# Two queues that load and store their own row groups, VK copied ahead of the late statistics, and statistics in chunks of 10 and 6

### What does this kernel compute?

```python
xn = (x - m) / sqrt(var + 1e-5)              # 32 groups of 16 channels
q = einsum('bcn,dc->bdn', xn, Wq) + bq       # D = 64
k = einsum('bcn,dc->bdn', xn, Wk) + bk
v = einsum('bcn,oc->bon', xn, Wv) + bv
vk = einsum('bcn,bdn->bcd', v, k)
out = einsum('bcd,bdn->bcn', vk, q)
y = gamma * out + xn + x
```

### Which lines change?

SyncE now stores and loads row groups 0 and 1 of each part, ScalarE row groups 2 and 3. A load waits on the semaphore of its own row group's store instead of the four stores of the part. Before, ScalarE's queue issued all stores and SyncE's all loads, except in the first and the last image. VectorE copies VK ahead of the statistics of the last two tiles instead of the last one. The statistics batches have 10 and 6 tiles; in the second half of an image VectorE takes 2, 3, 3 and 2 tiles of the next image's statistics in its four slots instead of 2, 2, 2 and 3. The product of the mean comes behind two projections instead of ahead of them. The transfer of bv_all is issued earlier, and VectorE waits for the small inputs later. ScalarE writes k_rows ahead of ksum_all. The output of tile 14 comes behind the transposes of k.

```diff
-    BATCH = 8
-    BATCHES = G // BATCH
+    BOUNDS = (0, 10, G)
+    BATCHES = len(BOUNDS) - 1
...
-        s_y = [sem(f"s_y{g}") for g in range(PARTS)]
+        s_y = [[sem(f"s_y{g}_{r}") for r in range(R)] for g in range(PARTS)]
...
+        def load_part(eng, p, c, r):
+
+            at_least(eng, s_y[c][r], (p - 1) * 16)
+            eng.dma_start(part(p, c, r), rows(x_v, p, c, r)).then_inc(s_x[p % 2][c], 16)
+
+        def store_part(eng, p, c, r):
+            eng.dma_start(rows(out_v, p, c, r), part(p, c, r)).then_inc(s_y[c][r], 16)
...
# SyncE
-            for p in range(1, IMAGES - 1):
+            for p in range(IMAGES):
                 for c in range(PARTS):
-                    sp.wait_ge(s_y[c], p * R * 16)
-                    load(p + 1, c, (0, 2, 1, 3))
+                    results_done(sp, p, c)
+                    for r in (0, 1):
+                        store_part(sp, p, c, r)
+                    if p + 2 < IMAGES:
+                        for r in (0, 1):
+                            load_part(sp, p + 2, c, r)
...
# ScalarE
-            def store(p, c, groups):
+            def store(p, c):
                 results_done(act, p, c)
-                for r in groups:
-                    act.dma_start(rows(out_v, p, c, r), part(p, c, r)).then_inc(s_y[c], 16)
+                for r in (2, 3):
+                    store_part(act, p, c, r)
+
+            def load(p, c):
+                if 1 < p < IMAGES:
+                    for r in (2, 3):
+                        load_part(act, p, c, r)
...
                 if not first:
                     vk_copies(p - 1)
+                    load(p, PARTS - 1)
                 if not tail:
                     mean_taken(p, 1)
+                if stores:
+                    store(p - 1, 0)
+                if not tail:
                     variance_taken(p, 1)
-                if stores:
-                    store(p - 1, 0, (2, 0, 3, 1))
-                if not tail:
                     shifts_taken(p)
                 if stores:
-                    store(p - 1, 1, (2, 0, 3, 1))
+                    load(p + 1, 0)
+                    store(p - 1, 1)
                 if not tail:
                     bias_taken(p)
-                    ksum_taken(p)
                     k_out(p, 0, 0)
                     k_out(p, 0, 1)
+                    ksum_taken(p)
                     kT_taken(p, 0, 0)
                 if stores:
-                    store(p - 1, 2, (2, 0, 3, 1))
+                    load(p + 1, 1)
+                    store(p - 1, 2)
...
+                    for g in range(SLOTS0 + 2, SLOTS0 + 8, 2):
+                        take_out(p - 1, g)
+                        load(p + 1, g // PART - 2)
+                        store(p - 1, g // PART - 1)
...
+                    load(p + 1, PARTS - 3)
+                    store(p - 1, PARTS - 2)
...
                     q_out(p)
                 if stores:
-                    store(p - 1, PARTS - 1, (2, 0, 3, 1))
+                    load(p + 1, PARTS - 2)
+                    store(p - 1, PARTS - 1)
...
# TensorE
-                        if u == 0:
-                            mean_product(p, 1)
-                        if u == 1:
-                            variance_product(p, 1)
...
                         for g in range(EARLY + 2 * u, EARLY + 2 * u + 2):
                             project(p, 0, g)
+                        if u == 0:
+                            mean_product(p, 1)
+                        if u == 1:
+                            variance_product(p, 1)
...
-                    if not first:
+                    if not first and v < FOURS - 1:
                         output(p - 1, SLOTS0 + 2 + 2 * v)
                 if not tail:
                     transpose_k(p, 1, 0)
+                if not first:
+                    output(p - 1, G - 2)
...
# VectorE
-            dve.wait_ge(s_small, 4 * 16)
...
-                    for g in range(LEFT + 1, G - 1):
+                    for g in range(LEFT + 1, G - 2):
                         statistics(p, g)
                 if not first:
                     vk_copies(p - 1)
                 if not tail:
-                    statistics(p, G - 1)
+                    for g in range(G - 2, G):
+                        statistics(p, g)
...
+                taken = 0
                 for v in range(FOURS):
                     if not first:
                         result(p - 1, SLOTS0 + 1 + 2 * v)
                     if p + 1 < IMAGES:
-                        statistics(p + 1, 2 * v)
-                    if not first:
+                        statistics(p + 1, taken)
+                        taken += 1
+                    if not first and v < FOURS - 1:
                         result(p - 1, SLOTS0 + 2 + 2 * v)
                     if not tail:
                         transpose_ahead(p, XTS + 2 * v)
                         transpose_ahead(p, XTS + 2 * v + 1)
                     if p + 1 < IMAGES:
-                        statistics(p + 1, 2 * v + 1)
-                        if v == FOURS - 1:
-                            statistics(p + 1, G // 2)
+                        for _ in range(1 if v in (0, FOURS - 1) else 2):
+                            statistics(p + 1, taken)
+                            taken += 1
+                if not first:
+                    result(p - 1, G - 2)
```

More of the change, by code:

```diff
@@ L88, in bass_groupnorm_linear_attention @@
         kmean = sb("kmean", [P, 1])
-        minus_half = sb("minus_half", [P, BATCH])
+        minus_half = sb("minus_half", [P, G])
         bn = sb("bn", [P, G, HALVES, 6])
@@ L196, in batch, with width @@
         def batch(b):
-            return slice(b * BATCH, (b + 1) * BATCH)
+            return slice(BOUNDS[b], BOUNDS[b + 1])
+        def width(b):
+            return BOUNDS[b + 1] - BOUNDS[b]
         def out_banks(p, g):
@@ L237, in _ @@
             sp.dma_start(W_nat[D:P, :], Wk).then_inc(s_weights, 16)
-            def load(p, c, groups):
-                for r in groups:
-                    sp.dma_start(part(p, c, r), rows(x_v, p, c, r)).then_inc(s_x[p % 2][c], 16)
             for c in range(PARTS):
-                load(0, c, (0, 1))
+                for r in (0, 1):
+                    load_part(sp, 0, c, r)
                 if c == 1:
@@ L250, in _ @@
                             .then_inc(s_small, 16)
+                    sp.dma_start(bv_all[:, :], bv.rearrange("(a n) -> a n", a=1).to_broadcast([P, C]))\
+                        .then_inc(s_small, 16)
             sp.wait_ge(s_x[0][PARTS - 3], R * 16)
             sp.dma_start(Wv_nat, Wv.rearrange("(o p) c -> p o c", p=P)).then_inc(s_wv, 16)
-            sp.dma_start(bv_all[:, :], bv.rearrange("(a n) -> a n", a=1).to_broadcast([P, C])).then_inc(s_small, 16)
             for c in range(PARTS):
@@ L257, in _ @@
                     sp.wait_ge(s_wc, 2 + CC)
-                load(1, c, (0, 2, 1, 3))
-            for p in range(1, IMAGES - 1):
+                for r in (0, 2, 1, 3):
+                    load_part(sp, 1, c, r)
+            for p in range(IMAGES):
                 for c in range(PARTS):
-                    sp.wait_ge(s_y[c], p * R * 16)
-                    load(p + 1, c, (0, 2, 1, 3))
-            for c in range(PARTS):
[L267 to L271, removed]
+                    results_done(sp, p, c)
+                    for r in (0, 1):
+                        store_part(sp, p, c, r)
+                    if p + 2 < IMAGES:
+                        for r in (0, 1):
+                            load_part(sp, p + 2, c, r)
+            for c in range(PARTS):
+                for r in range(R):
+                    sp.wait_ge(s_y[c][r], IMAGES * 16)
         @block.gpsimd
@@ L299, in deviations @@
                 spreads = bn[:, batch(b), :, 2::3]
-                neg = neg_mean[p % 2][:, batch(b)].unsqueeze(2).broadcast_to([P, BATCH, PIECES])
+                neg = neg_mean[p % 2][:, batch(b)].unsqueeze(2).broadcast_to([P, width(b), PIECES])
                 d, d2, e = dev[:, batch(b), :], dev2[:, batch(b), :], e2[:, batch(b), :]
@@ L325, in fold @@
                 pool.wait_ge(s_taken, MISC["var", p, b] + 1)
-                nc.gpsimd.tensor_tensor(a, gvar[:, batch(b)], minus_half[:, :], ALU.pow).then_inc(s_pow, 1)
+                nc.gpsimd.tensor_tensor(a, gvar[:, batch(b)], minus_half[:, batch(b)], ALU.pow).then_inc(s_pow, 1)
                 pool.wait_ge(s_pow, p * BATCHES + b + 1)
@@ L330, in fold @@
                     at_least(pool, s_proj, R * half_no(p, 0))
-                for g in range(b * BATCH, (b + 1) * BATCH):
+                for g in range(BOUNDS[b], BOUNDS[b + 1]):
                     nc.gpsimd.tensor_scalar(W_fold[:, g, :], W_four[:, g, :], scale_a[p % 2][:, g:g + 1], 1.0,
@@ L406, in mean_taken @@
                 act.wait_ge(s_misc, MISC["mean", p, b] + 1)
-                nc.scalar.activation(neg_mean[p % 2][:, batch(b)], ps_misc[:, 0:BATCH], ACT.Copy, scale=-1.0)\
```

(30 more changed lines are left out.)

### What did one profiled run look like?

The page is one execution under the profiler, slowest core; times in us unless marked ns, Lnnn a source line. Parts: engine busy times, 40 slices in busy tenths (PEclk is TensorE's granted clock), DMA queues, the critical chain, the costliest instruction groups (busy, mean ns, idle before and its releaser), DMA issues.

```text
span 1378.7 us, 25377 instructions
## 1 busy us (share of the span) xinstructions
PE 1185.3 (86%) x10260; PEld 418.6 (30%) x10260; DVE 930.3 (67%) x1139; ACT 291.4 (21%) x579; POOL 646.7 (47%) x1002
## 2 busy tenths in 40 slices
PE   0798989899997988979889897988979889898995
PEld 0333323232332323223232332323323232332321
DVE  4377675858767585776858768585675857758555
ACT  3122112222121222112212122221212221122220
POOL 1308264452734536255462744526345362644524
PEclk9899999999999999989999999999999999999998
DMA  9923857758575784847858576684757858577356
GB/s 244 229 62 111 245 163 225 235 154 250 167 233 176 214 254 132 248 142 218 260 151 247 147 236 199 185 267 129 244 154 214 252 137 256 150 238 221 93 153 244
DMA packets 83172, 271.69 MB, mean 197 GB/s; under 512 B 16752, under 2 KB 16752, under 8 KB 83056
## 3 DMA queue, kind: packets, MB, share of 16 engines
q1 hardware_dynamic: 42096, 135.82, 35.1%
q10 hardware_dynamic: 40960, 134.25, 31.3%
HBM read 135.79 MB, written 134.22 MB: 196 GB/s over the span
## 4 chain that ended last, share of the span: by engine, by line
PE 64%; DMA 14%; DVE 8%; issue 5%; ACT 4%; SPq 2%; POOL 1%; ACTq 1%; DVEq 0%; POOLq 0%
PE ps_p L638 32%; PE ps_ring L706 16%; PE ps_S L664 10%; DMA X<-in_x_dram 7%; DMA out_dram<-X 7%; DVE bn L814 3%; DVE xT L827 3%; ACT k_rows L463 3%; PE ps_misc L649 2%; SPq L241 2%; ACTq L502 1%; PE ps_misc L618 1%; ACT q_rows L468 1%; PE ps_misc L600 1%; DVE VK L844 1%
## 5 line engine op out<-in xcount | busy, mean ns | idle before, releaser
L638 PE MATMUL ps_p<-X,W_fold 32*128 32x512 f32 x4096 | 523.6, 636 | 12.1 <-POOL W_fold L332 12.1
L861 DVE TENSOR_TENSOR X<-ps_ring,X 128x1024 f32<-128x1024 f32 x201 | 245.2, 1220 | 310.0 <-PE ps_ring L706 309.8
L814 DVE BATCH_NORM_STATS2 bn<-X 128x6 f32<-128x512 f32 x512 | 319.5, 675 | 68.6 <-DMA X<-in_x_dram 60.8
L706 PE MATMUL ps_ring<-q_rows,VK 64*32 64x512 f32 x3936 | 279.0, 624 | 51.8 <-DVE VK L844 51.6
L827 DVE STREAM_TRANSPOSE xT<-X 128x1024 f32<-128x1024 f32 x256 | 303.0, 1218 | 11.7 <-PE ps_S L664 11.7
L353 POOL TENSOR_SCALAR X<-X,scale_a,beta 128x1024 f32<-128x1024 f32 x256 | 302.9, 1207 | 14.8 <-issue 14.8
L664 PE MATMUL ps_S<-xT,kT 128*64 128x512 f32 x1024 | 258.4, 610 | 38.6 <-DVE xT L827 27.5
L638 PEld LDWEIGHTS ps_p<-X,W_fold 32*128 32x128 f32 x4096 | 198.8, 193 | 250.7 <-issue 229.7
L360 POOL TENSOR_TENSOR X<-k_rows,X 128x1024 f32<-128x1024 f32 x45 | 105.9, 2353 | 252.4 <-ACT k_rows L492 252.4
L706 PEld LDWEIGHTS ps_ring<-q_rows,VK 64*32 64x32 f32 x3936 | 45.7, 106 | 240.5 <-issue 153.8
L326 POOL TENSOR_TENSOR scale_a<-gvar,minus_half 128x8 f32<-128x8 f32 x32 | 52.8, 1648 | 131.8 <-ACT gvar L412 131.8
(11 more groups left out here) (73 smaller groups left out, 469.7 us busy)
## 6 DMA issues: line engine op xcount, KB each, us to landing
X<-in_x_dram SPq DMA_DIRECT2D x496, 256.0 KB, 5.2
out_dram<-X ACTq DMA_DIRECT2D x496, 256.0 KB, 4.7
X<-in_x_dram ACTq DMA_DIRECT2D x16, 256.0 KB, 12.3
out_dram<-X SPq DMA_DIRECT2D x16, 256.0 KB, 5.2
X<-in_L_conv_Wv_dram SPq DMA_DIRECT2D x1, 1024.0 KB, 7.5
bv_all<-in_L_conv_bv_dram SPq DMA_DIRECT2D x1, 256.0 KB, 8.0
X<-in_L_conv_Wq_dram SPq DMA_DIRECT2D x1, 128.0 KB, 3.9
X<-in_L_conv_Wk_dram SPq DMA_DIRECT2D x1, 128.0 KB, 6.0
```

Of the source, the lines that this page charges most:

```text
L638: mm = nc.tensor.matmul(ps_p[:, r, :], W_fold[r * Q:(r + 1) * Q, g, :], X[p % 2][r * Q:(r + 1) * Q, g, h * TN:(h + 1) * TN], start=(g == 0 ...
L706: nc.tensor.matmul(banks[r * Q:(r + 1) * Q, h, :], VK[h * D:(h + 1) * D, g * Q:(g + 1) * Q], q_rows[p % 2][h * D:(h + 1) * D, r, :], start ...
L814: last = nc.vector.bn_stats(bn[:, g, h, :], X[p % 2][:, g, h * TN:(h + 1) * TN])
L861: nc.vector.tensor_tensor(y, out_banks(p, g), y, ALU.add).then_inc(s_done, 1)
```

### How fast was the old version?

| what | value |
|---|---|
| median of three runs | 1382.13 us (1372.98 to 1386.03) |
| the profiled execution, device time | 1380.4 us |
| its span in the profile | 1378.7 us |
| TensorE matmul busy (PE) | 1185.3 us, 86% |
| VectorE busy (DVE) | 930.3 us, 67% |
| GpSimd busy (POOL) | 646.7 us, 47% |
| ScalarE busy (ACT) | 291.4 us, 21% |
| HBM read, written | 135.79 MB, 134.22 MB; 196 GB/s over the span |
| mean granted TensorE clock | 0.961 |

### What was expected?

TensorE sets the pace, stopping at every image boundary. Savings of 15 x 1.9 = 28 us plus 4 at the start gave 1382 - 32 = 1350 us, forecast as 1354 for fuller slots, range 1334 to 1382.

### Faster or slower?

Run time went down by 0.95%.

The changed kernel takes 1368.35 us (median of seven runs, 1364.71 to 1371.16) against 1381.56 us for the kernel before in seven runs: a ratio of 0.9905, with a 95% interval of 0.9877 to 0.9933. It is faster by 13 us, about 1%, where 28 were forecast.

What follows compares the result with a forecast made beforehand.

Steps and rivals of the forecast that it cites:

- VK is no longer waited for: At image boundaries, TensorE's wait for VK, 51.6 us in 15 waits, goes once VectorE copies VK ahead of both late pairs.
- The gain is mostly given back by the late load: At each of 15 boundaries, ScalarE's half load, issued behind its VK copies, lands near 693.6; 0.5 us gain remains.
- The step that failed: At the boundary, the second output starts near 697.6 in place of 698.05, counted as 0.5 us at each of 15.
- The slots of the second half: One pair less ahead of the last slot's transposes: about 1.0 us an image; K rows ahead of K sum: 0.4 us.
- the 4 us that the forecast had held back for fuller slots: For second-half slots that turn out fuller than they look, the forecast was 1354 us where the terms gave 1350.
- The finer load waits: Waits of loads on their stores: they move loads that are mostly early enough, so nothing was counted.
- The start: Once, VectorE no longer waits 7.2 us for bv_all; 4 us of this was counted.
- The way to the other side: Late half load takes 7 us or more, second output 1.7 us later at 15 boundaries, about 1405 us; slower by over 1%: 0.10.

### Why was the prediction right and wrong?

**The main cause.** The kernel got 13 us faster (ratio 0.9905) and not the forecast 28, because the boundary between two images, the stretch from the first product for VK to the product of the K sum, gained nothing: 29.59 us against 29.50 before. The stop of TensorE that the earlier copy of VK removed came back one output later, through the place of two loads. ScalarE issues its half of the last part's load only after the product for VK is done, 11 us after it issued its own stores of that part. The statistics of the last two tiles then start 3.75 us late, and TensorE stops for their sums. With those two loads issued ahead of the VK copies, and nothing else changed, the boundary took 23.83 us and the kernel 1293.46 us instead of 1368.35. The 13 us that were gained lie in the second half of the images, 1.1 us in each, and in the start of the kernel.

**VK is no longer waited for: right.** The wait of TensorE for VK was forecast to go, and fell from 51.6 us to 3.8. The earlier copy alone, put into the kernel before, gave 1356.79 us against 1379.88.

**The gain is mostly given back by the late load: right in kind.** The prediction saw that half of the last part would be issued behind the VK copies and put the net gain at 0.5 us for each boundary, read off the start of the second output. In the boundary traced, the loads went out at 681.81 and landed by 686.5, 4.9 us after the product, earlier than the 6.0 that I had worked out. The second output started 8.8 us after the last projection ahead of VK (690.39 less 681.58), against 10.5 before (698.05 less 687.55). That is a gain of 1.7 us, better than forecast (1.8 as a mean of 13 boundaries). Yet the whole boundary gained nothing.

**The step that failed: the sum stopped at the second output.** Its earlier start, 697.6 in place of 698.05, was counted as time won for good, 0.5 us at 15 boundaries. Before, TensorE's idle 3.67 us lay ahead of the first output, and the slow matmuls after it (1.96 us for an output, 3.35 for two projections) were over when the second output began. After, TensorE idles 3.42 us behind the first output and 0.47 ahead of the second, and the slow ones (1.96 and 3.42 in place of 1.09 and 2.00, 2.3 us in all) come behind the start of the second. A granted clock of 0.50 stands in both. Over the boundary the idle time was shifted, not shortened (3.9 us before, 4.1 after, as means), and over the whole kernel TensorE's busy time is the same (1185.3 and 1184.9 us). The trace of the kernel before, with an output of 1.96 us right behind an idle of 3.67, showed this price, and I didn't use it. The Trainium skill, TensorE: Matmul & The Clock Gate, Part 1, says that the array runs at 2.4 GHz when busy and at half of that after it has been idle; this trace agrees, with 1.00 and 0.50.

**The slots of the second half: right in kind, a quarter too high.** The forecast was 1.0 us an image from the statistics, which now leave the last slot one tile less ahead of the transposes, and 0.4 from writing the K rows ahead of the K sum. Together the second half went from 49.00 to 47.93 us, 1.1 us. With the statistics put back in batches of 8 and 8, together with the places of the mean's product and of tile 14 that go with them, it took 48.66: these brought 0.7 us of the gain, and 0.3 are left for the K rows and the rest. The wait for transposes (27.5 us) is gone; in its place TensorE waits about 2.2 us an image for the result of tile 14. In 5 of the 13 images the matmuls behind that wait ran slow (four products of the sum in 1.97 us instead of 1.08), and those second halves took 48.5 to 50.1 us instead of 47.3.

**A term left out.** The fold of the first batch, in which GpSimd turns the variance into the scale of the weights, now has 10 columns: its power took 1.97 us instead of 1.65, and the stretch to the product for VK grew from 4.64 to 4.99 us. That is 5 us in 14 images.

**The sum as measured.** Against the forecast the boundaries brought about 9 us less, the second halves 5 less and the fold 5 less; the 4 us that the forecast had held back for fuller slots make up for part of it.

**The finer load waits: wrong to count nothing.** With the old use of the queues in the changed kernel the time is the same (1366.04 us), but the boundary is 5.4 us shorter and the second half 5.5 us longer. The new use of the queues lets the batch of 10 find its tiles in time. The Trainium skill, DMA: Bandwidth & Descriptors, in its section on issuing engines, says that queues of several engines run on the same 16 DMA engines and save only the time of issuing. The rates of 196 and 198 GB/s don't test this, since the same bytes were moved in a slightly shorter time; what the runs show is that the split also changed when a load could be issued.

**The start: about right, but from one trace each.** The forecast took 4 us because VectorE no longer waits for the transfer of bv_all. The first product of the sum starts at 69.63 us in place of 73.02. With the VK order alone, which leaves the first image as it was, it starts at 71.23, so half of the difference may be chance. The batch of 10 costs something here: with 8 and 8 it starts at 65.96.

**The way to the other side.** The prediction's slow case wanted a half load of 7 us or more, held up by stores and loads on the same queues, and ScalarE's waits at loads eating the gain of the slots. Neither came: the load took 4.3 us, and the second half got shorter. What bound the boundary was the place of that load behind ScalarE's wait for the product, which the main forecast had seen, and not the time that it took.

### What carries over to other kernels?

When a load is handed to an engine that also computes, look at what stands ahead of it in that engine's list, and not only at which queue carries it: here the load could go out 5 us ahead of the VK copy, and moving it ahead of one wait was worth 75 us. Count a removed stop through to where the engines run as before, with the slow matmuls that can follow a stop of TensorE; a stop that only moves by one step is worth nothing, as it was here. And run the parts of a combined change one by one: one part alone gave 23 us where the whole gave 13.

### What did the runs show of the hardware that was not expected?

- In the changed kernel a stop of TensorE cost about two thirds more than its length. After 3.4 us of idle time the granted clock stood at 0.50 and the next output and two projections took 2.3 us longer. With 14 such stops gone, TensorE's busy time fell by 31.9 us for the same matmuls.
- A shorter stop did this only sometimes, and its length alone did not decide. With the VK order alone, a stop of 3.08 us was followed by two projections in 2.00 us (granted clock 1.00), and one of 2.72 us by two projections in 2.71 us and an output in 1.96 (0.74 over the 3 us behind it). In the changed kernel the wait of 2.23 us for the result of tile 14 was followed by a clock of 1.00 in one image and of 0.68 and then 0.59 in another, with the same work ahead of it (window: us, busy time of each engine, PEclk, DMA share, GB/s):

```profile
665.97:668.40 2.43, 2.43 (x23) 0.76 (x24) 2.15 (x2) 0.18 (x1) 0.56 (x3) 1.00 0.94 381
```

```profile
417.80:420.40 2.60, 2.58 (x22) 0.98 (x22) 2.30 (x3) 0.18 (x1) 0.51 (x2) 0.68 0.96 320
```

- ScalarE's queue issued the loads at 681.81 us, while the two VK copies that stand ahead of them in its list ran from 681.76 to 682.72. Here the transfer, which waits for no result of the copies, was issued beside them; it was the wait ahead of the copies, for the product, that held it.
